# Layer 2's mask as 32-row products on four banks, the bias ahead of the query split, 128 stationary columns for the transposed scores

## The chip, the cores and the metric

One core of a Trainium2 chip. The time is the device time of one execution in microseconds (us), the lower the better; the profile is one execution of the same program recorded by the hardware profiler. The kernel is written by hand: each engine has its own instruction stream, and the streams meet at semaphores only. TensorE (PE in the profile, its weight loads PEld), VectorE (DVE), ScalarE (ACT), GpSimd (POOL) and SyncE (SP, which issues the DMAs) take part.

## The reference

The input x is 64 batches of 128 tokens by 128 channels, and a context of 64 x 120 x 128. Four layers follow one another; each is a cross attention of 16 heads of 8 channels, and then a feed-forward part of its own kind (two of eight experts, a quantized gated one, a soft decision tree, a channel mix with the previous token). Each part works on a layer norm of the running x and adds its result to x. The attention of a layer:

```
k = ctx @ Wk + bk;  v = ctx @ Wv + bv;  q = (norm(x) @ Wq + bq) / sqrt(8)
energy[b, head, i, j] = q . k                 # 128 queries i, 120 keys j
energy -= (masked out) * LARGE                # layer 0: lengths per batch; layer 2: one mask [128, 120]
x = x + softmax(energy over j) @ v (@ Wo) + bias
```

Layers 1 and 3 have no mask. Layer 2's mask is the same for all batches and heads, but it may differ from query to query and from key to key. Layer 1 has no output projection.

## The kernel before, in words

x stays in SBUF as 128 tokens on the partitions by 64 batches by 128 channels. An attention layer works in 16 groups of 4 batches, and a group in 8 steps: step u holds batch u // 2 and one half of the heads, eight of them. The first two and the last two groups are written out; the 12 between run in a loop on every engine, with two groups in one turn of the loop (`over_groups`).

Queries and keys are split into a high and a low f16 part on GpSimd (`split`), and SP's DMAs stack the parts (`restack`), so that a product with 32 contraction rows gives one head's scores in full precision. A step uses two of the four groups of 32 rows, and step u + 1 the other two. In a step TensorE does, in this order:

- `scores_of(u + 1)` (L400): 8 products, queries on the partitions, into the two banks of S; for layer 2 `mask_scores` adds the mask (below);
- `shifted_scores(u)` (L407): the same scores transposed, 120 keys on the partitions, 8 products into the two banks of T, once the exponential of step u - 1 has read T;
- in layer 2 the masks: `mask_scores` (L421) adds it to S in two products of 128 rows by 480 columns, `mask_shifted` (L435) to T in two of 128 rows by 512 columns. Both multiply a diagonal matrix of a huge negative number, `neg_big`, with `mask2_less` (the mask less the lowest of its row);
- `less_tops(u)` (L444): subtracts each query's maximum from T in 8 products whose stationary operand is the maximum repeated over 120 columns;
- in even steps the output projection, the transposing of the heads and the weighing of the values (`weigh`, L458) of earlier batches, in odd steps the transposing of the sums; and at u = 1, 3, 5, 7 the queries and values of the next group and the transposed norm (`turn_x`, L489) and keys of the one after.

DVE makes the maximum of S (L667), one per step, and scales and adds (L690) the finished heads to `x_bias`, which is x plus the bias row. ScalarE makes the exponential of T (L611, in layer 0 L609) and the copies out of PSUM. GpSimd does per group: `split_keys(n + 1)`, `context(n + 1)`, the split of the queries of n + 1 (L779, L782), the layer norm of n + 2 (L767, L771), and last `bias(n)` (L795), which makes `x_bias`. In layer 0 DVE replaces masked keys (L709) at u = 1 ahead of the key split. In layer 1, which has no projection, batch 0 is added to x at step 3, in the other layers at step 6.

`setup` comes first: SP loads the small inputs, x, the weights and the context; DVE makes x's statistics and then, in one chain, the lengths, the mask, the scaled and quantized weights; TensorE and ScalarE transpose these.

## Time and profile before

| | |
|---|---|
| time, median of 3 runs (lowest to highest) | 2711.43 us (2711.29 to 2721.96) |
| the profiled execution | 2715.21 us |
| its span, first to last instruction | 2713.4 us |
| mean granted clock of TensorE | 0.933 of full speed |
| TensorE products busy | 2295.9 us, 85% |
| TensorE weight loads busy | 1704.8 us, 63% |
| DVE busy | 1772.2 us, 65% |
| ACT busy | 1653.9 us, 61% |
| POOL busy | 632.6 us, 23% |

How to read it: products overlap one another, and loads overlap products, so the busy time of TensorE is the time in which at least one was under way. A group of the page gives the instructions of one line, what they write and read, how many there are, and what ended the idle time before them. An idle engine costs nothing unless the chain that sets the end passes through it; what bounds a stage is therefore read from the order of time in that stage. In the timeline a row of several instructions gives the start of the first and the time that all of them cover.

### The profile page before, as it was taken

The page shows a single profiled execution, that of the slowest core. Times are in us where ns is not written, and L with a number is a line of the kernel's source. Part 1 is how long each engine was busy: PE and PEld are TensorE (multiplying, and loading weights), DVE is VectorE, ACT ScalarE, POOL GpSimd, SP SyncE. Part 2 cuts the span into 40 slices and gives each one's busy share as a digit, 9 for nine tenths or more (in the row PEclk, how much of TensorE's full clock was granted, in tenths as well). Part 3 has the DMA queues.
Part 4 walks back from the last instruction along what each step waited for, and adds up shares of the span by engine and source line. Part 5 has one row for each costly group of instructions (what it writes and reads, how often), then busy time and mean ns, then how long its engine had stood idle before and what let it go on. Part 6 is the DMA issues. An engine that isn't in the chain of part 4 may idle for free. (4 is left out here: it accounts for less than half of the span.)

```text
span 2713.4 us, 85246 instructions
## 1 busy us (share of the span) xinstructions
PE 2295.9 (85%) x32277; PEld 1704.8 (63%) x32279; DVE 1772.2 (65%) x3804; ACT 1653.9 (61%) x2423; POOL 632.6 (23%) x682
## 2 busy tenths in 40 slices
PE   2999988999999999979999453699999776999976
PEld 1777765766666666757777322476666565777754
DVE  5676667677676767746666698354544486667778
ACT  1666667887778778846556358354444453667642
POOL 2333320000000000023333022323222055334315
PEclk9999998999999999979989775799999898999989
DMA  5111100000000000001111000111010000111101
GB/s 204 47 46 60 45 32 31 2 2 2 2 2 1 2 2 1 2 31 54 53 45 49 13 0 0 38 40 48 33 48 32 17 0 9 55 59 60 51 19 54
DMA packets 79004, 87.69 MB, mean 32 GB/s; under 512 B 9008, under 2 KB 74544, under 8 KB 77744
## 3 DMA queue, kind: packets, MB, share of 16 engines
q1 hardware_dynamic: 78768, 84.16, 8.8%
q8 instruction: 195, 3.19, 0.5%
q14 instruction: 41, 0.34, 0.0%
HBM read 14.92 MB, written 4.19 MB: 7 GB/s over the span
## 5 line engine op out<-in xcount | busy, mean ns | idle before, releaser
L667 DVE TENSOR_REDUCE att_top<-bank 128x8 bf16<-128x960 f32 x512 | 591.5, 1155 | 482.3 <-PE bank L400 267.1
L611 ACT ACTIVATE att_probs<-bank 120x1024 f32<-120x1024 f32 x384 | 393.4, 1025 | 378.8 <-PE bank L444 378.8
L1067 DVE SCALAR_TENSOR_TENSOR moe_h_part<-moe_hid,moe_h_part 128x1024 f16<-128x1024 f32 x256 | 311.4, 1224 | 216.8 <-ACT moe_h_part L983 216.3
L921 PEld LDWEIGHTS bank<-moe_w_part,moe_h_part 128*128 128x128 f16 x6144 | 356.6, 98 | 60.6 <-DVE moe_h_part L1067 29.6
L921 PE MATMUL bank<-moe_w_part,moe_h_part 128*128 128x128 f16 x6144 | 370.6, 219 | 26.2 <-DVE moe_h_part L1067 22.5
L910 PE MATMUL bank<-moe_x_part,moe_w_part 128*128 128x512 f16 x1536 | 363.2, 387 | 15.7 <-issue 14.5
L974 ACT ACTIVATE moe_hid<-bank 128x512 f32<-128x512 f32 x512 | 295.7, 595 | 128.1 <-PE bank L910 122.1
L444 PE MATMUL bank<-neg_ident,att_top 128*120 128x128 bf16 x4096 | 342.9, 228 | 4.2 <-issue 4.2
L444 PEld LDWEIGHTS bank<-neg_ident,att_top 128*120 128x120 bf16 x4096 | 286.8, 137 | 54.3 <-issue 6.0
L458 PE MATMUL bank<-att_probs,att_v_pad 120*32 120x128 f32 x8192 | 279.1, 277 | 1.0 <-ACT att_probs L611 1.0
L983 ACT ACTIVATE moe_h_part<-moe_hid 128x1024 f16<-128x1024 f32 x256 | 270.1, 1055 | 4.1
L910 PEld LDWEIGHTS bank<-moe_x_part,moe_w_part 128*128 128x128 f16 x1536 | 146.1, 100 | 177.6 <-issue 28.6
L400 PEld LDWEIGHTS bank<-att_k_stack,att_q_stack 32*128 32x128 f16 x4096 | 116.4, 94 | 215.7 <-issue 208.1
L407 PE MATMUL bank<-att_q_stack,att_k_stack 32*120 32x128 f16 x4096 | 227.3, 228 | 29.1 <-ACT att_probs L609 14.9
L400 PE MATMUL bank<-att_k_stack,att_q_stack 32*128 32x120 f16 x4096 | 201.3, 218 | 46.9 <-DVE att_top L667 34.4
L458 PEld LDWEIGHTS bank<-att_probs,att_v_pad 120*32 120x32 f32 x8192 | 209.9, 110 | 38.2 <-issue 32.5
L609 ACT ACTIVATE att_probs<-bank,bias,keep 120x1024 f32<-120x1024 f32 x128 | 154.1, 1204 | 105.1 <-PE bank L444 105.1
L755 POOL MEMSET att_v_pad<- 128x2048 f32 x8 | 14.4, 1828 | 852.4 <-POOLq L101 852.4
L407 PEld LDWEIGHTS bank<-att_q_stack,att_k_stack 32*120 32x120 f16 x4096 | 165.9, 130 | 48.6 <-issue 43.9
L779 POOL CAST att_k_part<-att_k_full 128x480 f16<-128x480 f32 x64 | 37.3, 582 | 669.9 <-ACT att_k_full L587 469.4
L1088 DVE SCALAR_TENSOR_TENSOR x_res<-bank,moe_weight,x_res 128x128 f32 (+1 forms) x512 | 143.4, 343 | 1.9 <-PE bank L921 1.9
L617 ACT ACTIVATE att_sums_out<-bank 128x256 f32<-128x256 f32 x256 | 98.1, 383 | 58.2 <-PE bank L458 55.0
(215 smaller groups left out, 3404.3 us busy)
## 6 DMA issues: line engine op xcount, KB each, us to landing
att_q_stack<-att_q_part SPq DMA_DIRECT2D x256, 128.0 KB, 2.1
att_k_stack<-att_k_part SPq DMA_DIRECT2D x256, 120.0 KB, 2.1
x_res<-in_x SPq DMA_DIRECT2D x4, 1024.0 KB, 8.7
out<-x_res SPq DMA_DIRECT2D x16, 256.0 KB, 2.0
ctxT<-in_ctx SPq DMA_DIRECT2D x2, 1920.0 KB, 22.7
pack_sb<-in_pack SPq DMA_DIRECT2D x1, 2123.0 KB, 16.6
w_sb<-in_w SPq DMA_DIRECT2D x1, 2048.0 KB, 29.1
moe_w<-in_w SPq DMA_DIRECT2D x8, 256.0 KB, 4.3
```

The costliest lines, as they stand in the source:

```text
L400: return t.matmul(S[:, gg, j * TK:(j + 1) * TK], q_stack[par][rows, j, b * P:(b + 1) * P], k_stack[par][rows, j, b * TK:(b + 1) * TK], sta ...
L407: t.matmul(T[0:TK, gg, j * P:(j + 1) * P], k_stack[par][rows, j, b * TK:(b + 1) * TK], q_stack[par][rows, j, b * P:(b + 1) * P], start=j = ...
L444: last = t.matmul(T[0:TK, gg, j * P:(j + 1) * P], top[u % 2][:, gg, j:j + 1].to_broadcast([P, TK]), C.neg_ident[:], start=False, stop=j == ...
L458: last = t.matmul(WEIGHED[32 * j:32 * j + 32, half * P:(half + 1) * P], v_pad[par][0:TK, 8 * b + PART * half + j, gg, :], probs[(2 * b + h ...
L609: last = a.activation(o, i, ACT.Exp, bias=C.bias0[0:TK, batch(n, b)], scale=C.keep0[0:TK, batch(n, b)])
L611: last = a.activation(o, i, ACT.Exp, scale=LIFT ** -2)
L667: v.tensor_reduce(top[u % 2][:], S[:, :, 0:GK].rearrange("p g (j k) -> p g j k", j=PART), AX.X, ALU.max)\
L910: last = t.matmul(H[c][:, :], w1_part[:, e, w, c, :], x_part[par][:, x, :], start=k == 0, stop=k == 2)
L921: last = t.matmul(Y[e % 2][:, b * D:(b + 1) * D], h_part[e % 2][:, h, c, b * P:(b + 1) * P], w2_part[:, e, w, c, :], start=c == 0 and k == ...
L974: a.activation(hid[e % 2][:, c, :], H[c][:, :], ACT.Silu, scale=1.0 / (X_LIFT * W_LIFT)).then_inc(silus, 1)
L983: a.activation(h_part[e % 2][:, 0, c, :], hid[e % 2][:, c, :], ACT.Copy, scale=H_LIFT).then_inc(h_hi, 1)
L1067: return v.scalar_tensor_tensor(out=out, in0=full, scalar=lift, in1=hi, op0=ALU.mult, op1=ALU.subtract)
```

## The change

1. Layer 2's mask. `mask2_less` becomes four blocks of 32 queries, [128, 4, 128], with the same content on each of the four groups of 32 rows, and a transposed and negated copy `mask2_turned` is made in setup. Each mask product has 32 contraction rows, a stationary operand of 128 columns and at most 4 x 32 moving columns. Per step there are 8 for the scores ahead and 8 for the shifted scores, taken in turns, so that four successive ones are on four row groups and four banks. They come after the shifted scores.
2. The transposed scores and the tops have 128 stationary columns in place of 120, in all layers. `k_stack` gets 8 more columns, filled with zeros once per layer; the eight rows of T beyond 120 are written and never read.
3. GpSimd does `bias(n)` after `context(n + 1)`, ahead of the query split.

```diff
+                for g in range(PART):
+                    sp.dma_start(mask_g[32 * g:32 * g + 32, :, :], A["mask"].rearrange("(i r) k -> r i k", i=PART)).then_inc(mask_in, 16)
                 for k in range(nx):
...
-                dve.wait_ge(mask_in, 16)
+                dve.wait_ge(mask_in, 16 * (1 + PART))
                 ch(v.tensor_reduce(lowest[:], mask_f[:], AX.X, ALU.min))
-                ch(v.tensor_scalar(C.mask2_less[:], mask_f[:], lowest[:], None, ALU.subtract))
+                for i in range(PART):
+                    n = min(32, TK - 32 * i)
+                    last = v.tensor_scalar(mask_copies[:, i, :, 0:n], mask_f[:, 32 * i:32 * i + n].unsqueeze(1).to_broadcast([P, PART, n]),
+                                           lowest[:], None, ALU.subtract)
+                ch(last)
+                ch(v.tensor_reduce(lowest_g[:], mask_g[:], AX.X, ALU.min))
+                ch(v.tensor_tensor(C.mask2_less[:, :, 0:TK], mask_g[:], lowest_g[:].unsqueeze(2).to_broadcast([P, PART, TK]),
+                                   ALU.subtract))
...
-                t.matmul(C.bank[7][:, 128:256], ones[:], diag[:], start=True, stop=True).then_inc(psum_ready, 1)
+                t.matmul(C.bank[7][:, 128:256], ones[:], diag[:], start=True, stop=True)
+                for i in range(PART):
+                    last = t.matmul(C.bank[5][:, i * P:(i + 1) * P], mask_copies[:, i, :, :].rearrange("p g r -> p (g r)"), C.neg_ident[:],
+                                    start=True, stop=True)
+                last.then_inc(psum_ready, 1)
...
+                a.activation(C.mask2_turned[:].rearrange("p i q -> p (i q)"), C.bank[5][:, :], ACT.Copy, scale=-1.0).then_inc(psum_read, 1)
...
-        k_stack = [ph.sb(f"k_stack{i}", [P, PART, GK], F16) for i in range(2)]
+        k_stack = [ph.sb(f"k_stack{i}", [P, PART, GK + P - TK], F16) for i in range(2)]
...
-                    t.matmul(T[0:TK, gg, j * P:(j + 1) * P], k_stack[par][rows, j, b * TK:(b + 1) * TK],
+                    t.matmul(T[:, gg, j * P:(j + 1) * P], k_stack[par][rows, j, b * TK:b * TK + P],
                              q_stack[par][rows, j, b * P:(b + 1) * P], start=j == 0, stop=False)
...
-                def mask_scores():
-                    for gg in range(2):
-                        last = t.matmul(S[:, gg, 0:GK], C.neg_big[:], C.mask2_less[:].unsqueeze(1).to_broadcast([P, PART, TK]),
-                                        start=False, stop=True)
-                    last.then_inc(scores, 1)
+                def mask_scores(half, gg, i):
+
+                    first = 32 * (2 * half + gg)
+                    rows, keys = slice(first, first + 32), slice(32 * i, min(32 * i + 32, TK))
+                    n = keys.stop - keys.start
+                    return t.matmul(S[:, gg, 0:GK].rearrange("p (j k) -> p j k", j=PART)[:, :, keys], C.mask2_turned[rows, i, :],
+                                    C.neg_big[rows, first:first + n].unsqueeze(1).to_broadcast([32, PART, n]),
+                                    start=False, stop=i == PART - 1)
+
+                def mask_shifted(half, gg, i):
+
+                    first = 32 * (2 * half + gg)
+                    rows = slice(first, first + 32)
+                    t.matmul(T[:, gg, :].rearrange("k (j q) -> k j q", j=PART)[:, :, 32 * i:32 * i + 32], C.mask2_less[rows, i, :],
+                             C.neg_big[rows, rows].unsqueeze(1).to_broadcast([32, PART, 32]), start=False, stop=False)
+
+                def mask(u, ahead, here):
+
+                    for i in range(PART):
+                        for gg in range(2):
+                            if ahead:
+                                last = mask_scores((u + 1) % 2, gg, i)
+                        for gg in range(2):
+                            if here:
+                                mask_shifted(u % 2, gg, i)
+                    if ahead:
+                        last.then_inc(scores, 1)
...
-                            last = t.matmul(T[0:TK, gg, j * P:(j + 1) * P], top[u % 2][:, gg, j:j + 1].to_broadcast([P, TK]),
+                            last = t.matmul(T[:, gg, j * P:(j + 1) * P], top[u % 2][:, gg, j:j + 1].to_broadcast([P, P]),
                                             C.neg_ident[:], start=False, stop=j == PART - 1)
...
+                pe.wait_ge(k_padded, 2)
                 turn_x(0)
...
                         if masked == "mask":
-                            if u + 1 < STEPS or not last_group:
-                                mask_scores()
-                            mask_shifted()
+                            mask(u, u + 1 < STEPS or not last_group, True)
                         less_tops(n, u)
...
                 for i in range(2):
+                    g.memset(k_stack[i][:, :, GK:], 0.0).then_inc(k_padded, 1)
+                for i in range(2):
                     g.memset(v_pad[i][:], 0.0).then_inc(padded, 1)
...
                         context(n + 1)
+                    bias(n, par)
+                    if not last_group:
                         split(n + 1, q_full, q_part, q_read, q_stacked, q_hi, q_split)
                     if not (isinstance(n, int) and n + 2 >= NG):
                         layer_norm(n + 2)
-                    bias(n, par)
...
-                        sp.dma_start(stack[p:P:PART, :, :], part[:, halves[p], :]).then_inc(stacked, 16)
+                        sp.dma_start(stack[p:P:PART, :, 0:part.shape[2]], part[:, halves[p], :]).then_inc(stacked, 16)
```

## Rows read from the trace of the kernel before

**Rows 1.** Source line L667 by layer: count, ns min/median/max, first and last start us.

```profile
L667 DVE TENSOR_REDUCE att_top<-bank x128: 1132/1157/1159, 1200.5 to 1518.3; 128x8 bf16<-128x960 f32 x128
...
L667 DVE TENSOR_REDUCE att_top<-bank x128: 1157/1158/1158, 1728.4 to 2144.7; 128x8 bf16<-128x960 f32 x128
...
L667 DVE TENSOR_REDUCE att_top<-bank x128: 1140/1158/1159, 2311.3 to 2604.1; 128x8 bf16<-128x960 f32 x128
```

**Rows 2.** Windows of one group, layer 2, then 3: busy us, counts, PEclk, DMA.

```profile
1893.00:1917.80 24.80, 24.57 (x389) 17.95 (x388) 13.17 (x24) 12.91 (x21) 7.25 (x8) 1.00 0.13 43
...
2438.00:2456.40 18.40, 18.24 (x358) 14.28 (x356) 12.97 (x26) 12.86 (x21) 7.25 (x8) 1.00 0.16 55
```

**Rows 3.** Timeline, weight loads at a turn of layer 2's loop: start, us covered, work, idle.

```profile
1831.64 0.23 PEld L400 LDWEIGHTS bank<-att_k_stack,att_q_stack 32*128 32x128 f16 x7 [2.58 <-issue]
```

**Rows 4.** Timeline, two steps of layer 2, TensorE.

```profile
1901.77 0.22 PE L400 MATMUL bank<-att_k_stack,att_q_stack 32*128 32x120 f16 x2
...
1902.16 0.58 PE L421 MATMUL bank<-mask_less,neg_big 128*128 128x480 bf16 x2
...
1903.01 0.61 PE L444 MATMUL bank<-neg_ident,att_top 128*120 128x128 bf16 x8
...
1904.82 0.43 PE L407 MATMUL bank<-att_q_stack,att_k_stack 32*120 32x128 f16 x8 [0.23 <-ACT att_probs L611]
...
1906.04 0.61 PE L444 MATMUL bank<-neg_ident,att_top 128*120 128x128 bf16 x8
...
1907.97 0.23 PE L400 MATMUL bank<-att_k_stack,att_q_stack 32*128 32x120 f16 x2
```

**Rows 5.** Timeline, one step of layer 3, TensorE and ScalarE.

```profile
2441.03 0.23 PE L400 MATMUL bank<-att_k_stack,att_q_stack 32*128 32x120 f16 x2
...
2441.42 0.66 PE L444 MATMUL bank<-neg_ident,att_top 128*120 128x128 bf16 x8
...
2442.11 1.02 ACT L611 ACTIVATE att_probs<-bank 120x1024 f32<-120x1024 f32 x1 [0.39 <-PE bank L444]
...
2443.04 0.38 PE L400 MATMUL bank<-att_k_stack,att_q_stack 32*128 32x120 f16 x8
...
2443.28 0.43 PE L407 MATMUL bank<-att_q_stack,att_k_stack 32*120 32x128 f16 x8
...
2443.64 0.66 PE L444 MATMUL bank<-neg_ident,att_top 128*120 128x128 bf16 x8
```

**Rows 6.** Source lines L400 and L407, weight loads.

```profile
L400 PEld LDWEIGHTS bank<-att_k_stack,att_q_stack x4096: 90/93/147, 64.7 to 2603.8; 32*128 32x128 f16 x196
...
L407 PEld LDWEIGHTS bank<-att_q_stack,att_k_stack x4096: 124/128/220, 66.7 to 2606.7; 32*120 32x120 f16 x196
```

**Rows 7.** Timeline, layer 1, maxima, query split, bias and the add behind it.

```profile
1403.30 1.16 DVE L667 TENSOR_REDUCE att_top<-bank 128x8 bf16<-128x960 f32 x1 [1.39 <-PE bank L400]
...
1412.19 1.16 DVE L667 TENSOR_REDUCE att_top<-bank 128x8 bf16<-128x960 f32 x1 [0.90 <-PE bank L400]
...
1410.68 0.61 POOL L779 CAST att_q_part<-att_q_full 128x512 f16<-128x512 f32 x1 [2.23 <-ACT att_q_full L582]
...
1414.87 1.27 POOL L795 TENSOR_TENSOR att_x_bias<-x_res,rows_sb 128x512 f32<-128x512 f32 x1
...
1416.29 0.29 DVE L690 TENSOR_TENSOR x_res<-att_heads_q,att_x_bias 128x128 f32 x1 [2.39 <-POOL att_x_bias L795]
```

**Rows 8.** Timeline, layer 0, layer norm, its transposes and the next wait.

```profile
247.39 1.04 POOL L771 TENSOR_TENSOR att_xn<-att_xn,shift 128x512 f32<-128x512 f32 x1 [0.25 <-POOL att_xn L767]
...
249.38 0.60 PE L489 MATMUL bank<-ident,att_xn 128*128 128x128 f32 x4
...
250.83 0.43 PE L407 MATMUL bank<-att_q_stack,att_k_stack 32*120 32x128 f16 x8 [0.54 <-ACT att_probs L609]
```

**Rows 9.** Setup: timeline of the issue of x, and group of L271.

```profile
2.21 2.06 SPq L205 DMA_DIRECT2D x_res<-in_x  x4
...
L271 DVE TENSOR_REDUCE setup_wabs<-pack_sb 128x3 f32<-128x384 f32 x2 | 1.1, 553 | 0.1
```

20 lines of the change are left out of this document (11 added, 9 removed).

## The prediction

> **What bounds the kernel now.** I read the page first (TensorE busy 85% of the span, nothing else above 65%), then the maxima of each attention layer, then the order of time inside one pair of steps. One maximum (L667) is made per step, 128 steps to a layer, so the distance from first to last over 127 is the pace [rows 1]: layer 1 (1518.3 - 1200.5)/127 = 2.50 us, layer 2 (2144.7 - 1728.4)/127 = 3.28 us, layer 3 (2604.1 - 2311.3)/127 = 2.31 us. Layers 2 and 3 run the same program but for the mask, so today's mask costs close to 1 us per step. In steady groups of eight steps [rows 2] TensorE is busy 24.57 of 24.80 us in layer 2 and 18.24 of 18.40 us in layer 3: 3.10 and 2.30 us per step. What layer 2 has over 127 x 3.10 = 394 us, some 22 us, lies at the turn of its loop [rows 3], where TensorE stands at "issue" although its data are there; layer 3 has no such excess.
>
> Two limits lie close together. One is TensorE's own queue. The other is the ring of bank T: exponential, shifted scores, mask, tops, next exponential. In layer 3 [rows 5] the exponential starts 2442.11 - 2441.42 = 0.69 after the tops, takes 1.02, the shifted scores start 0.15 after its end, and the tops start 0.36 after them: 2.22. A step is the later of ring and queue. So time taken from shifted scores, mask or tops is on both, and counts in full.
>
> **The mask products.** Before, in an even step [rows 4], the mask lasts from 1902.16 to 1903.01, 0.85 us, for four full-array products. In an odd step the shifted scores start at 1904.82 (0.23 of it a wait for the exponential) and the tops at 1906.04, 1.22 later; without a mask this is 0.36 [rows 5], so again 0.86. After, there are 16 products of 32 rows by 128 columns, on four row groups and four banks. Such products are in the trace: the 16 of scores and shifted scores, on the same four row groups and banks, take 2441.42 - 2441.03 = 0.39 us to the first full-array product [rows 5]. In that 0.39 is the change from row groups to the whole array: eight cost 0.24 when row products follow (2443.04 to 2443.28) and 0.36 when the full array follows (2443.28 to 2443.64), so 0.12. Sixteen more thus cost 0.27; that is my value, since these rows have the same shape, groups and banks. Cheapest: nothing is left but the stream, 0.2. Dearest within the mechanism: only two groups at a time, twice 0.24 = 0.48.
> The new pair: the odd step is set by the ring, 0.69 + 1.02 + 0.15 + 0.36 + 0.27 = 2.49. The even one by the queue: from tops to the next scores 1907.97 - 1906.04 = 1.93 [rows 4], 0.05 more since the tops' first weights no longer load behind a full product, then 0.39 + 0.27: 2.64. Together 5.13 against 6.20, 0.53 per step, 127 x 0.53 = 67 us. At 0.48 it is 40 us, at 0.2 it is 76 us. DVE isn't next: a maximum of 1.16 has over 2.4 us. The scores' signal now comes at the end of the interleaved mask instead of after the first half of it; as the whole mask is shorter than that half was (0.27 against half of 0.85) no maximum is later.
>
> **128 stationary columns.** This acts in all four layers, on 8 shifted products and 8 tops per step. A load of 120 columns takes 128 ns, one of 128 columns on the same 32 rows 93 ns [rows 6]; eight products behind the long loads take 0.43 us, behind the short ones 0.38 [rows 5]. So 0.05 per eight, 0.10 per step at most if the tops gain as much; loads mostly overlap products, so I take 0.08. Floor 0 (loads all hidden), ceiling 0.15 (0.10 and a first load on each side of the exponential's wait). Per layer 127 x 0.08 = 10 us. In layers 1, 2 and 3 it counts in full, 30 us; in layer 0 I count 5 (next part). Together 35, bounds 0 and 70.
> The Trainium skill ("TensorE: Matmul & The Clock Gate", LDWEIGHTS) has a load cost columns/1.2 ns, by which 128 columns are dearer than 120 by 7 ns, some 0.1 us per step for 16; its section on weight-path modes has a fast load, on for 128 weights that are not FP32. The rows side with the second for the f16 loads, and the tops' weights, a bf16 value repeated along the columns, meet that condition too. If the tops stayed on the slow load, the term would be near its half.
>
> **x plus bias ahead of the query split.** In layer 1 the bias (POOL L795) ends at 1414.87 + 1.27 and the add of batch 0 waits 2.39 us for it on DVE, with the next maximum queued behind [rows 7]. Pace between such waits: 1403.30 to 1412.19 are four steps, 2.22 each, against 2.50 on average. Moved, the bias (1.27) stands in front of the query split, where GpSimd waits 2.23 us for the queries anyway [rows 7]: it fits, with 0.9 to spare, so the split, the four query DMAs that SP issues behind it and the next layer norm are not later. Gain 317.8 - 127 x 2.22 = 36 us (30 if a few groups keep a wait, 38 at most). If the gap closed, the split would be up to 1.27 late, and the queries are needed only five steps on.
> Layers 2 and 3 have the same gap and no wait for the bias: nothing. Layer 0 has no gap, as its key split itself waits for DVE, so query split, query DMAs and layer norm move 1.27 later. The norm ends at 248.43, its transposes start at 249.38 [rows 8]: 0.95 slack, so 0.3 late, some 0.7 when the steps before have become shorter; 0.54 of it TensorE waits for the exponential anyway. This eats about half of what the wider columns give in layer 0: the 5 us above. Bounds: 0, and 14 x 1.0 = 14 us.
>
> **Setup.** Four more DMAs go out on SP ahead of x; x's own four take 2.06 to issue [rows 9], and DVE's statistics, then all of setup, hang on x: 2 us. DVE gets a second reduction of 480 elements a row (384 take 0.55 [rows 9]), a subtraction of that size and three short ones, about 2 us, all in its chain. The turned mask ends in four products and one more copy on ScalarE, about 1 us. Sum +5 (bounds 2 and 8). The k_stack tails: two memsets of 32 elements a row per layer, in front of GpSimd's long ones, covered by DVE's norm chain; without cover under 1 us in all. Stack DMAs keep their rows of 480 and their number.
>
> **Sum.** -67 - 35 - 36 + 5 = -133. The profiled execution took 2715.21 (span 2713.4), so 2582; the median shown, 2711.43, lies 3.8 below it, so **2578 us**.
>
> **Rivals.**
> (a) Forecast as above: 0.60.
> (b) The small terms fail: the 16 mask products run two at a time (+27) and the loads turn out hidden (+35), or one of them. For: nothing in the trace has 32 row products in a row. Against: [rows 5]. About 2605 to 2640, middle 2615; 0.18.
> (c) Code loading. Two groups, one turn of the loop, hold 2 x (389 + 388) = 1554 products and loads in layer 2 and 2 x (358 + 356) = 1428 in layer 3 [rows 2]; layer 2 stands 2.58 us at the turn [rows 3], layer 3 doesn't. The change adds 12 products and 12 loads to each of 16 steps: 1938, and each passes faster. If the stall, today 22 us over five turns, doubled and TensorE's clock fell with it, +30: about 2608; 0.13. If the code's rate held back the whole loop, more.
> The Trainium skill ("Runtime: NRT & Kernel Launch", Instruction fetch mechanics) gives TensorE room for 2048 instructions in blocks of 256 and says that a taken branch out of the window stalls. The stall at the turn agrees; that it is there with 1554 and the waits between, and not with 1428, puts the edge lower than 2048. By either the new loop is outside, and only the stall's size is open.
> (d) The change doesn't do what it says in layer 1: the add waits for something else on GpSimd, or the queries come late. Half of 36 is lost: 2596 to 2614; 0.05. Against: the 2.23 gap and the 0.9 left in it.
> (e) Slower. The mask products queue one behind another, as successive ones of a row group write the same bank. It decides where 16 of them cost more than today's 0.85 by (35 + 36 - 5)/127 = 0.52, at 1.37 us per step, 86 ns each; at a full load in front of each product (93 ns, [rows 6]) 16 take 1.5 us and the total is about 2728; with each waiting for the whole of the one before, far more. Against: scores and shifted scores do the same and run 16 in 0.27. 0.04.
>
> **How the numbers follow.** Likeliest: (a), 2578. Low end: the mask at 0.2, the loads at 0.13, 9 and 25 us, about 2545. High end: into (b) and (c), 2630, which leaves out (e) and the far parts of (b) and (c), and the case in which everything is at its best. Within 0.5% is what a measurement of this kernel can hardly tell from no change (2698 to 2725). Faster 0.95, same 0.02, slower 0.03.
>
> **What would show it.** Layer 2's maxima 2.5 us apart in steady groups, layer 1's 2.15 with no wait of the add for L795, layer 3's 2.22; loads of shifted scores and tops near 95 ns; from the first shifted product to the tops 0.6 us in layer 2; the first maximum of layer 0 about 5 us later. Wrong if layer 3 keeps 2.30 (loads were hidden), if layer 2's groups stand above 22 us, or if its turns of the loop cost over 6 us each.

## The result and the profile after

The changed kernel takes 2589.16 us (median of 4 runs, 2586.11 to 2594.67), beside 2713.84 us for the kernel before on the same chip: a ratio of 0.954, 95% interval 0.951 to 0.957. That is 125 us less, where 133 less was forecast. The profiled execution took 2586.11 us, with a span of 2584.4.

Line numbers have moved: scores L400 are now L419, shifted scores L407 are L426, the mask products are L443 (for the scores ahead) and L451 (for the shifted scores), the tops are L480, the maximum is L702, the exponential L646, the add L725, the bias L832.

The maxima of layers 1, 2 and 3, one row for each layer's stretch (they answer to [rows 1]; columns: line, engine, operation, tiles, shapes, count, then busy us and mean ns, then idle time before and what ended it):

```profile
L702 DVE TENSOR_REDUCE att_top<-bank 128x8 bf16<-128x960 f32 x128 | 147.3, 1150 | 75.9 <-PE bank L419 74.4 <-issue 1.5
L702 DVE TENSOR_REDUCE att_top<-bank 128x8 bf16<-128x960 f32 x128 | 148.2, 1158 | 157.2 <-PE bank L443 157.2
L702 DVE TENSOR_REDUCE att_top<-bank 128x8 bf16<-128x960 f32 x128 | 147.9, 1155 | 93.4 <-PE bank L419 91.9
```

Their starts give each layer's pace. First to last maximum (127 steps), in us:

| | layer 0 | layer 1 | layer 2 | layer 3 | first maximum of layer 0 at |
|---|---|---|---|---|---|
| before | 329.0 | 317.8 | 416.4 | 292.8 | 65.3 |
| after | 321.0 | 280.5 | 340.7 | 284.1 | 69.7 |
| difference | -8.0 | -37.3 | -75.7 | -8.7 | +4.4 |

These five add up to -125.3; another -3.3 is in the stage of the experts, which the change doesn't touch. The spans differ by 129.0. Layer 2 as a whole scatters: the same code of it took 347.7 and 348.0 us in the profiles of runs 8 and 9 below, and the stage of the experts scatters between 802.9 and 807.4 us from maximum to maximum over all the profiles. Steady groups repeat to a few hundredths of a us, so what a product costs is read from them.

One steady group of eight steps in layer 2, and one in layer 3 (as [rows 2]; columns: window, its length, busy us and count of each engine, granted clock, DMA share, GB/s):

```profile
1728.00:1747.60 19.60, 19.44 (x485) 15.20 (x483) 12.45 (x25) 12.84 (x20) 7.25 (x8) 1.00 0.17 56
2300.00:2317.80 17.80, 17.64 (x359) 13.42 (x357) 12.74 (x25) 12.79 (x21) 7.25 (x8) 1.00 0.17 58
```

Layer 2's group went from 24.80 to 19.60 us with 96 products more in it. TensorE is busy all through, as before. From first maximum to first maximum a steady group is 19.63 us (24.81 before), and in layer 3 it is 17.84 (18.39). Two steps of layer 2 in order of time (as [rows 4]; start us, duration us, engine, line):

```profile
1805.65 0.23 PE L419 MATMUL bank<-att_k_stack,att_q_stack 32*128 32x120 f16 x2
...
1806.22 0.62 PE L480 MATMUL bank<-neg_ident,att_top 128*128 128x128 bf16 x8
...
1806.88 1.02 ACT L646 ACTIVATE att_probs<-bank 120x1024 f32<-120x1024 f32 x1 [0.55 <-PE bank L480]
...
1807.60 0.39 PE L419 MATMUL bank<-att_k_stack,att_q_stack 32*128 32x120 f16 x8
...
1808.05 0.23 PE L426 MATMUL bank<-att_q_stack,att_k_stack 32*128 32x128 f16 x2
1808.08 0.10 PEld L443 LDWEIGHTS bank<-neg_big,mask_turned 32*128 32x128 bf16 x2
1808.08 0.23 PE L443 MATMUL bank<-neg_big,mask_turned 32*128 32x128 bf16 x2
1808.11 0.23 PE L426 MATMUL bank<-att_q_stack,att_k_stack 32*128 32x128 f16 x2
...
1808.61 0.62 PE L480 MATMUL bank<-neg_ident,att_top 128*128 128x128 bf16 x8
...
1810.55 0.23 PE L419 MATMUL bank<-att_k_stack,att_q_stack 32*128 32x120 f16 x2
```

Even step: 1806.22 - 1805.65 = 0.57 from first score to tops. Odd step: 1808.61 - 1808.05 = 0.56 from first shifted product to tops; it was 1.22. The same stretches in layer 3, without a mask, are 0.35 and 0.33 (below), so 16 mask products cost 0.22 to 0.23 us a step; the steady groups give the same, (19.63 - 17.84)/8 = 0.22. Between, the ring: 0.66 from tops to exponential, 1.02 the exponential, 0.15 to the shifted products. The pair lasts 1810.55 - 1805.65 = 4.90. The trace also shows mask products (L443) starting between shifted products (L426) that stand ahead of them in the program.

Layer 3 after, as [rows 5]:

```profile
2299.44 0.23 PE L419 MATMUL bank<-att_k_stack,att_q_stack 32*128 32x120 f16 x2
...
2299.79 0.62 PE L480 MATMUL bank<-neg_ident,att_top 128*128 128x128 bf16 x8
...
2301.62 0.40 PE L426 MATMUL bank<-att_q_stack,att_k_stack 32*128 32x128 f16 x8
2301.94 0.45 PEld L480 LDWEIGHTS bank<-neg_ident,att_top 128*128 128x128 bf16 x8
2301.95 0.62 PE L480 MATMUL bank<-neg_ident,att_top 128*128 128x128 bf16 x8
```

The loads of layer 2 (min/median/max ns, as [rows 6]): those of the shifted scores fell from 128 to 93 ns, those of the tops from 133 to 98; the first line is of the tops in the kernel before, the others are of after.

```profile
L444 PEld LDWEIGHTS bank<-neg_ident,att_top x1011: 128/133/225, 1731.6 to 2145.0; 128*120 128x120 bf16 x169
```

```profile
L426 PEld LDWEIGHTS bank<-att_q_stack,att_k_stack x1016: 90/93/147, 1685.5 to 2024.3; 32*128 32x128 f16 x170
L451 PEld LDWEIGHTS bank<-neg_big,mask_less x1016: 92/93/147, 1685.8 to 2024.5; 32*128 32x128 bf16 x170
L480 PEld LDWEIGHTS bank<-neg_ident,att_top x1010: 95/98/151, 1686.5 to 2024.8; 128*128 128x128 bf16 x169
```

The turn of layer 2's loop, as [rows 3]:

```profile
1771.99 0.23 PEld L419 LDWEIGHTS bank<-att_k_stack,att_q_stack 32*128 32x128 f16 x7 [4.20 <-issue]
1815.77 0.23 PEld L419 LDWEIGHTS bank<-att_k_stack,att_q_stack 32*128 32x128 f16 x7 [3.76 <-issue]
```

It stands 3.8 to 4.2 us where it stood 2.5 to 3.0 (4.4 at the last turn). Layer 2 is 29.5 us above 127 steady steps (340.7 - 127 x 2.45); before it was 22.7. Of the 7 us between, the five turns hold under half: a turn's first group is 4.5 to 5.8 us longer than a steady one, where it was 3.0 to 6.4, 24.8 us for all five against 22.2. The larger part is the layer's first group, 23.9 us where a steady one is 19.6; before it was 25.2 beside 24.8.

Layer 1, in the step with the add of batch 0 (as [rows 7]):

```profile
1380.48 1.04 POOL L804 TENSOR_TENSOR att_xn<-x_res,rstd 128x512 f32 x1
1381.77 1.04 POOL L808 TENSOR_TENSOR att_xn<-att_xn,shift 128x512 f32<-128x512 f32 x1 [0.25 <-POOL att_xn L804]
...
1381.88 1.08 DVE L725 TENSOR_TENSOR x_res<-att_heads_q,att_x_bias 128x128 f32 x1 [0.21 <-DVE att_heads_q L713]
```

The wait for the bias is gone (2.39 us before), but this one add of each group now takes 0.96 to 1.08 us in the loop, where its fellows take 0.29 to 0.36, beside GpSimd's layer norm. The step it is in lasts 2.98 to 3.06 us.

### The profile page after: what moved, and what is told of

Same layout as the page of the kernel before. It is cut to its first block and busy times, and to the rows that moved or that the text cites. A ratio compares the mean times of both kernels' runs of the same rounds, so it can differ in the third digit from the quotient of the medians.

```text
span 2584.4 us, 88350 instructions
## 1 busy us (share of the span) xinstructions
PE 2181.2 (84%) x33817; PEld 1611.8 (62%) x33819; DVE 1770.1 (68%) x3809; ACT 1654.4 (64%) x2424; POOL 634.6 (25%) x692
## 5 line engine op out<-in xcount | busy, mean ns | idle before, releaser
L702 DVE TENSOR_REDUCE att_top<-bank 128x8 bf16<-128x960 f32 x512 | 591.2, 1155 | 418.7 <-PE bank L419 258.5
L646 ACT ACTIVATE att_probs<-bank 120x1024 f32<-120x1024 f32 x384 | 393.2, 1024 | 256.0 <-PE bank L480 256.0
L480 PE MATMUL bank<-neg_ident,att_top 128*128 128x128 bf16 x4096 | 323.2, 223 | 0.0
L480 PEld LDWEIGHTS bank<-neg_ident,att_top 128*128 128x128 bf16 x4096 | 234.5, 99 | 54.5 <-issue 2.9
L419 PEld LDWEIGHTS bank<-att_k_stack,att_q_stack 32*128 32x128 f16 x4096 | 116.8, 94 | 210.3 <-issue 202.8
L419 PE MATMUL bank<-att_k_stack,att_q_stack 32*128 32x120 f16 x4096 | 200.1, 216 | 41.3 <-DVE att_top L702 20.9
L426 PE MATMUL bank<-att_q_stack,att_k_stack 32*128 32x128 f16 x4096 | 207.2, 218 | 17.7 <-ACT att_probs L644 7.0
L816 POOL CAST att_k_part<-att_k_full 128x480 f16<-128x480 f32 x64 | 37.3, 582 | 625.2 <-ACT att_k_full L622 431.0
L426 PEld LDWEIGHTS bank<-att_q_stack,att_k_stack 32*128 32x128 f16 x4096 | 128.2, 93 | 37.5 <-issue 32.9
```

Source lines behind the costliest of these rows:

```text
L419: return t.matmul(S[:, gg, j * TK:(j + 1) * TK], q_stack[par][rows, j, b * P:(b + 1) * P], k_stack[par][rows, j, b * TK:(b + 1) * TK], sta ...
L426: t.matmul(T[:, gg, j * P:(j + 1) * P], k_stack[par][rows, j, b * TK:b * TK + P], q_stack[par][rows, j, b * P:(b + 1) * P], start=j == 0, ...
L480: last = t.matmul(T[:, gg, j * P:(j + 1) * P], top[u % 2][:, gg, j:j + 1].to_broadcast([P, P]), C.neg_ident[:], start=False, stop=j == PAR ...
L646: last = a.activation(o, i, ACT.Exp, scale=LIFT ** -2)
L702: v.tensor_reduce(top[u % 2][:], S[:, :, 0:GK].rearrange("p g (j k) -> p g j k", j=PART), AX.X, ALU.max)\
```

## The experiments

Where layers are quoted, they are first to last maximum, as in the table. All totals are medians, beside the kernel before on the same chip (2713.7 to 2719.8); the runs were made on three chips, so a few us between the totals of two runs say nothing, and the ratios and the layers are to be compared. Runs 5 and 6 are medians of two executions, the others of four to eight.

**1. The bias alone.** The kernel before with only this edit:

```diff
                         context(n + 1)
+                    bias(n, par)
+                    if not last_group:
                         split(n + 1, q_full, q_part, q_read, q_stacked, q_hi, q_split)
                     if not (isinstance(n, int) and n + 2 >= NG):
                         layer_norm(n + 2)
-                    bias(n, par)
```

> The kernel before with the bias ahead of the query split and nothing else. Forecast: layer 1 loses its wait, 317.8 us from first to last maximum become about 290 (the forecast's 36 less some 8 to 10, as in the kernel after the add of batch 0 runs beside GpSimd's layer norm and takes 1.0 instead of 0.29 us). Layer 0 gets later by 3 to 6 us (the norm is late and nothing gives it back), layers 2 and 3 stay at 416 and 293. Total -20 to -28 us against before. Rival 1 (the collision is not from the move): layer 1 at 282, total -36. Rival 2 (layer 0 has slack): layer 0 stays at 329.

Measured 2682.42 us, 0.989 (0.986 to 0.991), 31 less. Layer 1 went from 317.8 to 287.1, layer 0 from 329.0 to 328.4. So the later layer norm costs layer 0 nothing, where 3 to 6 us had been expected. The slow add is there already, with two adds in layer 1 that are one group apart:

```profile
1301.32 0.88 DVE L690 TENSOR_TENSOR x_res<-att_heads_q,att_x_bias 128x128 f32 x1 [0.21 <-DVE att_heads_q L678]
1305.81 0.29 DVE L690 TENSOR_TENSOR x_res<-att_heads_q,att_x_bias 128x128 f32 x1
...
1319.27 0.95 DVE L690 TENSOR_TENSOR x_res<-att_heads_q,att_x_bias 128x128 f32 x1 [0.21 <-DVE att_heads_q L678]
```

**2. The columns alone.** k_stack with its zero tail, and 128 stationary columns in shifted scores and tops; the old mask.

```diff
-                    t.matmul(T[0:TK, gg, j * P:(j + 1) * P], k_stack[par][rows, j, b * TK:(b + 1) * TK],
+                    t.matmul(T[:, gg, j * P:(j + 1) * P], k_stack[par][rows, j, b * TK:b * TK + P],
...
-                            last = t.matmul(T[0:TK, gg, j * P:(j + 1) * P], top[u % 2][:, gg, j:j + 1].to_broadcast([P, TK]),
+                            last = t.matmul(T[:, gg, j * P:(j + 1) * P], top[u % 2][:, gg, j:j + 1].to_broadcast([P, P]),
```

> The kernel before with 128 stationary columns and nothing else. Theory: 0.07 us per step wherever the ring of bank T or TensorE sets the pace: layer 3 292.8 to 284, layer 0 329 to 320, layer 2 416 to 408, layer 1 317.8 to about 312 (its stall stays). Total -28 to -36 us. Rival (part of layer 0's gain of 8 us came from elsewhere): layer 0 stays near 329. Rival (loads matter only where the mask is short): layer 2 stays at 416.

Measured 2695.77 us, 0.993 (0.991 to 0.995), 18 less. Layer 0 to 320.8, layer 3 to 283.8: 8 to 9 each. Layer 1 (316.8) and layer 2 (417.8) gained nothing to speak of: in layer 1 the wait for the bias takes up what the loads give, and in layer 2 groups fell from 24.81 to 24.54 or 24.57, half of what they fall by with the new mask (20.17 in run 3 to 19.63 in the changed kernel), while the five turns of the loop together rose by 4 us, which is within their scatter.

**3. The mask alone.** Its 16 products and its setup, with 120 columns in shifted scores and tops and the bias where it was.

```diff
                         if masked == "mask":
-                            if u + 1 < STEPS or not last_group:
-                                mask_scores()
-                            mask_shifted()
+                            mask(u, u + 1 < STEPS or not last_group, True)
```

> The kernel before with the new mask and nothing else (120 stationary columns for shifted scores, shifted mask and tops). Theory: layer 2's steady group from 24.8 to 20.3 us (19.6 in the kernel after, and 8 x 0.08 for the columns), first to last maximum 416 to about 347, layers 0, 1 and 3 as before, setup 4 to 5 us longer. Total -62 to -68 us. Rival (the 128 columns are what makes sixteen products cheap): group above 21.5 us and total under -50. The sum of the three parts alone should be the whole change, -125, within 6 us if they don't need one another.

Measured 2656.67 us, 0.979 (0.976 to 0.981), 57 less. Layer 2 from 416.4 to 350.0 (groups 20.2): 66 less, and 5.6 of it goes to setup (first maximum at 70.9), 3 to layer 1 in this profile (321.0). The three edits alone sum to 31 + 18 + 57 = 106; together they give 125. Of the 19 between, 16 are the columns in layers 1 and 2, which count only once the wait for the bias and the full-array mask are gone: 287.1 to 280.5 and 350.0 to 340.7 (in steady groups of layer 2 from 20.17 to 19.63, which is 8.6 over the layer).

**4. The tops at 120 columns**, in the changed kernel:

```diff
-                            last = t.matmul(T[:, gg, j * P:(j + 1) * P], top[u % 2][:, gg, j:j + 1].to_broadcast([P, P]),
+                            last = t.matmul(T[0:TK, gg, j * P:(j + 1) * P], top[u % 2][:, gg, j:j + 1].to_broadcast([P, TK]),
```

> The kernel after with the tops back at 120 stationary columns; the shifted scores keep 128. Theory (both kinds of product gain alike, half each): layer 3 from 284.1 to about 288.5, total +14 to +18 us against the kernel after, so about 2604. Rival A (the tops carry it all, since their first load stands alone behind the change from row groups to the whole array, and the eight follow on one array): layer 3 back at 292, total +30. Rival B (the shifted scores carry it): total within 5 us of the kernel after.

Measured 2609.02 us, 0.962 (0.959 to 0.965), 20 above the changed kernel. Layer 3 went up to 289.2: the tops bring 5 of its 8.7 us, the shifted scores the rest. The loads of these tops take 133 ns again.

**5. The four mask products of a bank in a row**, so that successive ones share a row group:

```diff
-                    for i in range(PART):
-                        for gg in range(2):
+                    for gg in range(2):
+                        for i in range(PART):
                             if ahead:
                                 last = mask_scores((u + 1) % 2, gg, i)
-                        for gg in range(2):
+                    for gg in range(2):
+                        for i in range(PART):
                             if here:
                                 mask_shifted(u % 2, gg, i)
```

> The kernel after with the sixteen mask products in another order: four successive ones on the same row group and bank, then the next group, instead of going round four groups. Theory (products of one row group follow each other every 53 to 60 ns, and only different groups overlap): sixteen then cost 0.6 to 0.9 us, layer 2's steady group rises from 19.6 to 22 to 25 us, total +25 to +80. Rival (TensorE takes later products past waiting ones, so that the order of issue does not matter): steady group within 0.4 us of 19.6.

Measured 2590.89 us, 0.954 (0.951 to 0.957): no difference. Groups of layer 2 are 19.7 in place of 19.6. The order in which the program issues these products is not what makes them cheap.

**6. More mask products**: 28 in a step in place of 16.

```diff
-                    for i in range(PART):
+                    for i in [*range(PART - 1), *range(PART)]:
```

> The kernel after with 12 to 16 more mask products per step (the blocks 0 to 2 are added twice, so 28 per step; masked scores are lowered twice). Theory: twelve more cost 12/16 of the price of sixteen, 0.17 to 0.20 us by the forecast's 0.27 and the 0.19 to 0.22 read after; steady group of layer 2 from 19.6 to 21.0 to 21.2 us. Rival (products are cheap because they hide in the odd step's wait for the exponential): group under 20.4. Rival (queue behind each other at 50 ns): group at 24.

Measured 2645.45 us, 0.974 (0.972 to 0.977). A group of layer 2 takes 22.3 to 22.8 in place of 19.6: 0.34 to 0.40 us a step for 12 products, 28 to 33 ns each, while the first 16 cost 0.22 to 0.23, 14 ns each. Twelve at the forecast's price would have been 0.17 to 0.20. A steady group:

```profile
1711.70:1734.50 22.80, 21.32 (x583) 16.66 (x582) 12.66 (x25) 12.84 (x20) 7.26 (x8) 1.00 0.15 48
```

TensorE is no longer busy throughout (21.3 of 22.8 us). Of the 3.2 us that this group is longer, TensorE stands 1.3; its busy time rose by 1.9, 20 ns for each of the 96 products more. Part of the standing is the supply of code, as in run 7: three pauses in and just before this group (1.21, 0.72 and 1.03 us), which a group of the changed kernel doesn't have, stand 257 and 256 instructions apart. So the price of one more product is between 20 and 33 ns here, which is still above 14. That the first 16 are cheap because they share their time with the scores and shifted scores on other row groups, and more of them can't, fits this but is not shown.

The turns of this run stand twice, in the scores and again 19 instructions later:

```profile
1784.68 0.23 PEld L419 LDWEIGHTS bank<-att_k_stack,att_q_stack 32*128 32x128 f16 x7 [4.01 <-issue]
1787.84 0.13 PEld L426 LDWEIGHTS bank<-att_q_stack,att_k_stack 32*128 32x128 f16 x4 [2.91 <-issue]
```

**7. Layer 2's loop written out** on TensorE, in the changed kernel: no branch, the code of all sixteen groups in a line.

```diff
+def over_groups_flat(body):
+    for n in range(NG):
+        body(n, n % 2, n == 0, n == NG - 1)
...
-                over_groups(pe, group)
+                if l == 2:
+                    over_groups_flat(group)
+                else:
+                    over_groups(pe, group)
```

> The kernel after with layer 2's loop written out on TensorE alone, all 16 groups in a row; the other engines keep their loops. Theory (code loading at the taken branch makes the 24 to 27 us that layer 2 has over its steady pace): no group over 20.2 us, layer 2 from 340.7 to about 314 us, total -22 to -28 us against the kernel after, and no dips of the granted clock in the layer. Rival (another engine's turn of the loop, or data, holds TensorE): groups of 24 us stay. Rival (a long row of new code can't be loaded at 50 instructions per us): steady group above 20.2 everywhere.

Measured 2591.83 us, 0.954 (0.952 to 0.956): no gain. The turns are gone, but nine of the sixteen groups now take 21.9 to 23.9 us:

```profile
1750.00:1773.60 23.60, 21.17 (x489) 16.25 (x488) 12.67 (x24) 12.45 (x19) 7.26 (x8) 1.00 0.14 46
```

These are the products of a group of 19.6. TensorE stands 2.4 us in between, and its busy time is 1.7 us longer, as the pauses cut into what had overlapped (L424 are the scores here):

```profile
1744.17 0.16 PEld L424 LDWEIGHTS bank<-att_k_stack,att_q_stack 32*128 32x128 f16 x5 [0.77 <-issue]
1750.51 0.14 PEld L424 LDWEIGHTS bank<-att_k_stack,att_q_stack 32*128 32x128 f16 x4 [1.22 <-issue]
```

These pauses end in "issue", wait for no other engine, and stand at places that move from group to group. The places follow a count. A group in the loop has two pauses of its own (0.70 and 0.76 us, in the steps 0 and 2). Those that it doesn't have, of 0.6 to 1.3 us, start at 1738.29, 1744.17, 1750.51, 1756.40, 1762.56 us and go on to 1915.36, 31 in all, and each stands 255 to 257 of TensorE's instructions behind the one before (a group has 1015). So code comes in pieces of 256 instructions, and code in a line is not loaded as fast as TensorE uses it here, 1015 instructions in 19.6 us. In the last groups these pauses are gone, and it is open why.

**8. Layer 3's loop made longer** by eight semaphore increments after the tops of each step, nothing else:

```diff
                         less_tops(n, u)
+                        if l == 3:
+                            for _ in range(8):
+                                apart(pe, C)
```

> The kernel after with 8 semaphore increments more per step on TensorE in layer 3, which wait for nothing: 128 more instructions per turn of the loop, 1557 become 1685, the number that layer 2 had before. Theory (the length of the code decides whether a turn stalls, and the edge lies between 1557 and 1685): every second group of layer 3 in the loop is 3 to 5 us longer than the others, total +15 to +30 us. Rival (layer 2's stall is from its mask or its data): all groups of layer 3 alike, longer only by what the increments take (under 0.5 us per step).

Measured 2704.56 us, 0.995 (0.994 to 0.997). Two things show. The increments themselves are dear:

```profile
2442.74 0.62 PE L480 MATMUL bank<-neg_ident,att_top 128*128 128x128 bf16 x8
2443.96 0.46 PE L519 MATMUL bank<-pack_sb,att_headsT 128*128 128x128 f32 x2 [0.60 <-issue]
```

From tops to the next product 1.22 us, where it is 0.45 without them: 0.77 for eight, 96 ns each. And layer 3's loop now has turns: the groups at the turn take 28.2 to 29.4 beside 23.2 to 23.6, where layer 3 had 17.8 throughout. So what makes a turn stand is the loop's code, not the mask: with 1557 instructions of TensorE in one turn (all that the trace lists for it, not products and loads alone) layer 3 has no stall, and with 1685, as many as layer 2 had before, a turn's first group is 5 to 6 us longer. Of the 110 us that layer 3 gained in length most are the increments' own price, against the 15 to 30 us expected for both.

The trace also lists the DMAs that load code. In four turns of layer 3's loop there is one of them in the changed kernel, and there are 36 in this run, of 16 KB each (columns: packets, MB, share of the 16 DMA engines):

```profile
q8 instruction: 1, 0.02, 0.0%
...
q8 instruction: 36, 0.59, 1.2%
```

Layers 0 and 1 of the changed kernel, with 1557 and 1488 instructions in a turn, load nothing in theirs; layer 2 loads 40 in four turns, and loaded 35 before. A loop below the edge is kept, one above it is loaded again in every turn.

**9. The add apart from the norm.** The changed kernel; in layer 1 the second instruction of GpSimd's norm waits for the add of batch 0:

```diff
                     pool.wait_ge(xn_step, n + 1)
+                    if l == 1 and not (isinstance(n, int) and n < 2):
+                        pool.wait_ge(added, GB * (n - 2) + 1)
                     apart(pool, C)
```

> The changed kernel, with one wait more on GpSimd in layer 1 alone: the second instruction of the layer norm waits until the add of batch 0 is done, so that the two don't stand beside each other. Theory (the add, which reads two operands from SBUF, is slowed from 0.29 us to 1.08 us by GpSimd's work beside it, because the two engines share an interface): the one slow add of each group goes back to 0.29 us, the step of 2.99 us falls to about 2.2, the group of layer 1 from 17.65 to about 17.0, the layer from 280.5 to 268 to 273 us, the kernel by 8 to 12 us, 2577 to 2582. Rival (the add is late for another reason, or the norm that starts later now holds up the group after): layer 1 stays within 3 us of 280.5 or grows. The other layers are as in the changed kernel: 321, 341, 284.

The total, 2589.54 us, 0.952 (0.951 to 0.954), can't be told from the changed kernel's: layer 2, whose code is the same, took 347.7 in this profile against 340.7, which hides an effect of this size. Layer 1 by itself is clear. No add in the loop takes longer than 0.37 us any more, the norm waits 0.90 for that of batch 0, and the step goes from 2.98 to 3.06 down to 2.27:

```profile
1382.64 1.04 POOL L804 TENSOR_TENSOR att_xn<-x_res,rstd 128x512 f32 x1
1384.58 1.04 POOL L810 TENSOR_TENSOR att_xn<-att_xn,shift 128x512 f32<-128x512 f32 x1 [0.90 <-DVE x_res L725]
```

```profile
L725 DVE TENSOR_TENSOR x_res<-att_heads_q,att_x_bias x64: 291/292/491, 1210.9 to 1482.0; 128x128 f32 x48, 128x128 f32<-128x128 f32 x16
```

That the add was slow because of GpSimd's instruction beside it is thus shown. It was not slowed in proportion but held: in the changed kernel's loop the slow adds start 0.11 to 0.23 us into that instruction, take 0.96 to 1.08, and each ends 0.15 after it, while the instruction takes 1.04 as always. But the layer gained 3.7 us (280.5 to 276.8), not 8: the step after the slow one had been short (1.70) and is now 2.04. Over the pair the 0.7 to 0.8 us shrink to some 0.4.

**10 and 11. Without the lone increments.** Run 8 priced an instruction that TensorE issues three times in each step of every layer. Taken out ahead of the scores, the shifted scores and the tops (the waits stay), without and with the edit of run 9:

```diff
                 def scores_of(u, par):
-                    apart(pe, C)
...
                     wait(pe, exps, STEPS * n + u)
-                    apart(pe, C)
...
                     pe.wait_ge(maxed, STEPS * n + u + 1)
-                    apart(pe, C)
```

> The changed kernel without the three semaphore increments that TensorE issues in each step by themselves (ahead of the scores, of the shifted scores and of the tops), in all four layers; the waits stay. In the padded layer 3 each such increment took 85 to 90 ns. Theory (each holds TensorE's queue for that long, and in layers 2 and 3 the queue is on the path that sets the step): 0.17 to 0.26 us a step off layers 2 and 3 (22 to 33 us each), about half of it in layers 0 and 1, where VectorE, GpSimd or the queue of ScalarE take part of a step: 60 to 110 us in all, 2480 to 2530. Rival 1 (an increment costs that much only in a row of eight, and a single one beside a wait is hidden by the wait): within 10 us of the changed kernel. Rival 2 (what follows on VectorE and ScalarE, maxima of 1.16 us and exponentials of 1.02 us, is the bound of layers 0, 1 and 3): only layer 2 gains, 20 to 30 us.

> Both edits: the increments gone and the norm of layer 1 held until the add of batch 0 is done. If the two are independent, the gains add: the time of the kernel without the increments less 8 to 12 us, 2470 to 2520 by the first theories, all of the difference in layer 1. If layer 1 is then set by GpSimd's own work in a group, the gate's part is lost: equal within 3 us to the kernel without the increments.

Measured 2544.96 us, 0.936 (0.935 to 0.938), and 2541.97 us, 0.935 (0.934 to 0.937): 44 and 47 below the changed kernel. Neither theory nor rivals had the size: layer 0 gained 8.7, layer 1 9.0, layer 2 20.0, layer 3 5.9. A steady group of layer 3 went from 17.84 to 17.47, of layer 2 from 19.63 to 19.26, so 15 ns for one of its 24 increments, a sixth of the price in a row of eight: beside a wait most of it is hidden. In layers 0 and 1 it is 22 to 25 ns (groups 20.2 to 19.65 and 17.65 to 17.05). Of layer 2's 20 us only 6 are its steps; 14 are at the turns and in the first group. The gate adds 6.8 us in layer 1 (271.5 to 264.7) in the two profiles, a little under the 8 to 12 expected; the totals, 3 us apart, can't tell that.

**12. Without the other increments too** (ahead of the weighing, the keys, and behind the wait for the stacks):

```diff
                     pe.wait_ge(k_stacked, 16 * PART * (n + 1))
-                    apart(pe, C)
...
                         pe.wait_ge(v_read, n + 1)
-                    apart(pe, C)
                     for half in range(2):
...
                     wait(pe, xnT_ready, n + 1)
-                    apart(pe, C)
```

> The gated kernel without its three increments a step, and now also without TensorE's last lone increments: one ahead of the weighing (four in a group), one behind the wait for the stacks and one ahead of the keys (one each in a group). Theory (each lone increment holds TensorE's queue for 40 to 90 ns and the queue sets the step in layers 2 and 3): 6 a group, 0.25 to 0.5 us a group in layers 2 and 3, 4 to 8 us each, half of that in layers 0 and 1, 10 to 20 us in all: 2522 to 2532 beside 2542. Rival (these stand beside waits that end late anyway, for the exponentials or for the stacks): within 4 us of the gated kernel without three, 2538 to 2546, and the groups stay 19.3 and 17.5 us in layers 2 and 3. The turns of layer 2's loop (2.3 to 4.0 us dearer than a group beside them) shrink further if what decides them is the length of the loop's code.

Measured 2562.1 us, 0.943 (0.941 to 0.945): 20 **slower** than run 11, with less code: twelve increments fewer in a turn, though only three instructions fewer in the trace (2018 against 2021), since nine waits that had stood with an increment are now instructions of their own. Layers 0, 1 and 3 are the same to 0.7 us (311.9, 265.4, 277.9 against 311.7, 264.7, 277.9), and so are the steady groups of layer 2 (19.3). All of the difference is at the turns, 26.3 to 27.5 against 21.6 to 23.3. Run 11 stands once in a turn, here in the weights ahead of the scores:

```profile
1784.13 0.12 PEld L419 LDWEIGHTS bank<-att_k_stack,att_q_stack 32*128 32x128 f16 x4 [3.61 <-issue]
```

and run 12 twice, the second time among the shifted scores that follow:

```profile
1790.26 0.12 PEld L418 LDWEIGHTS bank<-att_k_stack,att_q_stack 32*128 32x128 f16 x4 [3.31 <-issue]
1793.15 0.13 PEld L425 LDWEIGHTS bank<-att_q_stack,att_k_stack 32*128 32x128 f16 x3 [2.67 <-issue]
```

The second stall comes 20 instructions behind the first, at every turn. The loads of code differ by one a turn: 36 in four turns of layer 2 in run 11, 40 in run 12.

```profile
q8 instruction: 36, 0.59, 1.5%
...
q8 instruction: 40, 0.66, 1.6%
```

Three instructions less in a turn of the loop can't be dearer by their number. The reading that fits both the rows and the loads: where the loop's first instruction stands in its piece of 256 decides how many pieces a turn touches, and whether the second is needed before it has come. The placing of the code was not varied by itself; and the changed kernel also has 40 loads in four turns, with one long stall in each, so the number of loads alone doesn't decide it.

## Why the prediction was nearly right, and where it missed

**The mask, -67: measured -66.4** (run 3 against before, in layer 2). The price of 0.27 us for 16 products, taken from the 16 scores and shifted scores in [rows 5], measured 0.22 to 0.23 as part of a step. The pair of steps was put together from a ring side and a queue side in the same way as the trace does it: 0.66 + 1.02 + 0.15 against 0.69 + 1.02 + 0.15, then 1.94 against 1.98 for the queue. The whole pair is 4.90 against 5.13 less twice 0.08, 4.97. That the layer agrees to 0.6 us is partly luck: in run 3 a steady step gained (24.81 - 20.17)/8 = 0.58 where 0.53 was forecast, 74 us over the layer, and 7 of them were lost again at the turns and in the first group, for which the main sum had nothing. What the prediction did not see is that this price holds for these 16 only (run 6). The reason that it gave, four row groups and four banks in turn, is not needed in program order (run 5); whether it is needed at all no run shows.

**The columns, -35: measured about -33**: 8.2 in layer 0 (run 2), 6.6 in layer 1 (run 1 to after), 9.3 in layer 2 (run 3 to after), 8.7 in layer 3, where 5, 10, 10, 10 were forecast. Layer 3 went from 18.39 to 17.84 a group, 0.07 a step against 0.08. The tops did load fast (98 ns), so the case of half the term fell away, and run 4 shows that they bring over half of it. The missed term is layer 0's: half of its gain was to be lost to the later layer norm. Run 1 shows 0.6 us less in layer 0, not more, and layer 0 after (321.0) is that of run 2 without the moved bias (320.8). The delay of 0.3 to 0.7 us was put on the path, and the runs show that it is not on it.

**The bias in layer 1, -36: measured -30.7** (run 1). This is the step that failed. The mechanism was right: the bias fits in the gap ahead of the query split, and the add no longer waits for it. What was left out is what stands beside the add once it no longer waits. The norm did not move: its first instruction starts 1.9 us after the query split, before (1410.68 to 1412.59) as after. The add moved, to where its heads are ready, and there the norm's second instruction is under way. The trace of before has it already; the heads (L678) end at 1413.90, and L771 runs from 1413.87:

```profile
1413.61 0.29 DVE L678 TENSOR_TENSOR att_heads_q<-bank,att_inv_sum 128x128 f32<-128x128 f32 x1
...
1413.87 1.04 POOL L771 TENSOR_TENSOR att_xn<-att_xn,shift 128x512 f32<-128x512 f32 x1 [0.24 <-POOL att_xn L767]
```

So the wait for the bias had kept the two apart. Now the add takes 0.9 to 1.1 us in place of 0.29, with the next maximum queued behind. Run 9 took the overlap away: 3.7 of the 8.7 us by which layer 1 as a whole fell short of its 46. The rest is the first group, 19.2 us in place of the forecast's even pace, and a steady step of 2.17 in place of 2.14. The Trainium skill ("GPSIMD Engine Reference", Specifications) has GpSimd share its SBUF interfaces with VectorE, with contention against a VectorE instruction that has two SBUF inputs. The trace agrees: in layer 1 the add reads att_heads_q and att_x_bias, both in SBUF, and took 1.08; in layer 3 its first input is a PSUM bank, and there, in the kernel before, 13 adds ran beside GpSimd's bias (L795, 128x512) in 0.29 us each. That the shared interface is what holds the add fits both, and no run varies it by itself.

**Setup, +5: measured +4.4.**

**Code loading**, the rival with 0.13, came true in small. What layer 2 has above its steady steps rose from 22.7 to 29.5 us, +7 (+14 in the profiles of runs 8 and 9, with the same code), not the +30 of a doubling; at the turns themselves it is +2.7. Run 8 shows that the loop's code is the cause, between 1557 and 1685 instructions a turn; runs 11 and 12, that its length is not all of it: at 2021 instructions a turn costs 2.3 to 4 us more than a steady group, at 2018 it costs 7 to 8 more. The Trainium skill ("Runtime: NRT & Kernel Launch", Instruction fetch mechanics) has code loaded in blocks of 256 instructions, with room for 2048 on TensorE, and a stall at a branch out of what is loaded. The stall at the branch agrees, and so does the block: the pauses of run 7 are 255 to 257 instructions apart. The room doesn't: a turn of 1685 instructions is loaded again each time (run 8). The same section has the crossing from block to block mostly hidden; run 7 doesn't agree, with 2 to 4 us a group lost in code without a branch.

By the list of what would show it: layer 2's steady steps 2.45 (2.5), layer 3's 2.23 (2.22), loads of 93 and 98 ns (95), 0.56 to 0.57 us to the tops (0.6), the first maximum 4.4 us later (5), turns of 4.5 to 5.8 us (not over 6). Layer 1's steps are 2.21 where 2.15 stood, with no wait for the bias.

The sum for the profiled execution was 2582 and it took 2586.11: layer 1 +8.7, layers 2 and 3 +1.3 each, layer 0 -3.0, setup -0.6, the experts' stage -3.3, all together +4.4, and the rest of the kernel about -0.4. That it came so close is in part luck: the 8.7 missed in layer 1 were met by layer 0's 3.0, for which the forecast had a reason that proved wrong, and by 3.3 in a stage that the change doesn't touch and that scatters by as much. Layer 2's +1.3 is itself a difference, some 5 us better in the steady steps and some 7 worse around them.

## What to carry to other kernels

When a wait is taken away, look at what the instruction behind it will then stand beside: here a VectorE add with two SBUF operands came to stand beside a GpSimd instruction, and was held until that was over. Before adding products to a loop on TensorE, count its instructions per turn, and look for "issue" at the first product behind the branch; below the edge a turn is free, above it three instructions more or less went with 20 us of the kernel's time. Price the small instructions of the queue too: three lone increments a step, of which no busy time shows, went with 44 us here (30 in the steps, the rest around layer 2's turns), and run 11 (2541.97 us) beats both kernels.

## What the runs showed of the hardware that was not expected

- A product of 32 rows and 128 stationary columns costs about 14 ns in the step for the first 16, and 20 to 33 ns when twelve more follow (run 6).
- TensorE lets products of one row group pass waiting products of another: in the fence of layer 2 the first L443 starts at 1808.08, ahead of the L426 at 1808.11 that the program has before it. The row order in the program made no difference (run 5).
- A lone semaphore increment on TensorE takes 96 ns in a row of eight, 15 to 25 ns beside waits.
- A VectorE add of 128x128 with both operands in SBUF takes 0.29 us alone and 0.88 to 1.08 us beside a GpSimd instruction of 128x512 that began before it; it ends 0.15 us after that instruction does, wherever it started (13 adds of run 1 and 13 of the changed kernel).
- A loop of 1557 instructions of TensorE is not loaded again, one of 1685 is, by nine loads of 16 KB in each turn (run 8).
- Code in a line is not free: layer 2's group without any branch took 22 to 24 us in nine of sixteen groups, with pauses every 256 instructions, and 19.6 in the loop.
